# A decoder layer on one core: the cross-attention with heads on their own partitions, 64-row score products, and scores two units ahead

## The chip, the cores and the metric

The kernel runs on one core of a Trainium2 chip. Times are device microseconds of one execution. The engines are TensorE (PE), its weight loads (PEld), VectorE (DVE), ScalarE (ACT), GpSimd (POOL) and the DMA queues that SyncE (SP) starts. Each engine works through its own instructions in order; between engines there are only semaphores.

## The reference

A decoder layer for 2 rows of 512 tokens of width 128: causal self-attention with 16 heads of 8 and a relative bias, residual and layernorm; then cross-attention; residual and layernorm; a mixture of 8 experts, residual and layernorm. Only the cross-attention changes:

```python
xn = layernorm(x) * ln_g + ln_b
q = split_heads(xn @ Wq)                    # 16 heads of 64
k, v = split_heads of the halves of xn @ Wkv
mem = split_heads(memories @ Wm)            # 32 memories
k = concatenate([k, mem], axis=2)           # 544 keys
v = concatenate([v, mem], axis=2)
attn = softmax(q @ k.T * 64 ** -0.5)
out = (attn @ v) @ Wo + bo
```

## The kernel before

**Stages.** Attention A (the self-attention) takes 32 groups of 32 queries, `gg` 0 to 31, four score tiles each. Into its last groups the first steps of the cross-attention are laid: xnT of row 0, and the projections of head pair 0 and Q of pair 1. Then come 64 *units* of the cross-attention, then the experts.

**A unit.** Two heads make a pair, with 64 partitions each of the 128 of a projection. There are 8 pairs for each of 2 rows, 16 in all (`pg`), and 4 tiles of 128 queries (`it`) in each; u = 4 pg + it. A unit computes, for both heads, scores (128 x 544 in two chunks of 272, PSUM banks 0 and 1 for head 0, 2 and 3 for head 1), maximum (`max_b`), exponential with sum (`exp_b`), reciprocal (`recip_b`), normalisation, transposes of the probabilities (banks 4 and 5, the memory keys' part in bank 6), their evacuations (probT_b[0] and probTm by VectorE, probT_b[1] by ScalarE), the products with V into bank 6 (L926, L929: *PV* below; the heads use different columns of the array), and ScalarE's copy to outT_b.

**Precision.** Scores are float32r products of parts, high (rounded) and low (the rest). Before, a 128-row operand holds both parts: `k_split[k]` has for head h the high part of its keys on the head's own 64 partitions and the low part on the other 64, `q_high` holds the high part of Q on both halves, `q_low` the low part on the own half and zeros on the other. Two products over 128 rows then give q_high k_high + q_high k_low + q_low k_high. Eight products of 272 columns a unit (L781).

**Order on TensorE in a unit u** (L854 on): scores of head 0 of u+1, transposes of head 0 and 1 of u, scores of head 1 of u+1, a piece of projection of a later pair, PV of u. The projection of a pair goes through bank 7 in pieces: Q at it 3 two pairs ahead, K at it 0, V in two halves at it 1 and 2, MEM (the memories' keys and values) at it 0 through bank 6. Projections of Q and K from pair 2 on are three float32r products of 512 columns (L743 to L745).

**Who evacuates.** Q: ScalarE writes q_raw and the two own halves of q_high; VectorE copies the two other halves (L1095); GpSimd subtracts for q_low (L379). K: ScalarE writes k_raw and the two high parts, GpSimd subtracts. MEM: VectorE, six small instructions. Head 0 is normalised by GpSimd (L364), head 1 by VectorE (L1109).

**VectorE's order in unit u** (L1176 on): max of head 0 of u+1, probT_b[0] of u, probTm of u, MEM piece at it 0, max of head 1 of u+1, the two reciprocals of u+1 with the normalisation of head 1, the q_high casts at it 1, w_high at it 2. At units 0 and 32 a residual (`residual_a`, `residual_b`) and at units 0 to 2, 32 and 34 parts of layernorms are laid in. TensorE does wo_a(1) in unit 0 and 32 output products (L889) in unit 32. Pairs 1 to 4 of each row run as a loop of two trips (`Fori`) on all four engines; the others are written out.

Of the kernel before, what the change touches and what calls it, by code (L numbers as in the profile page):

```python
# [27 lines left out]
P = 128  # L28
# [28 lines left out]
B_LOOPS = 2  # L57
# [30 lines left out]
OTHER = OWN[::-1]  # L88

TOKENS = (slice(0, S), slice(M, KEYS))  # L90
MEMORIES = (slice(S, KEYS), slice(0, M))
Q, MEM, K, V = range(4)
Q_REP_PARTS = ((0, slice(0, P)), (0, slice(P, S)), (1, slice(0, S)))
A_PJ, V_PJ, G_PJ = 7, 8, 4
A_Q, A_K = 3, 6
V_MEM = 6


def decoder_layer(nc, x, ctx, wq, bq, wk, bk, wv, bv, wo, bo, rel, ln_g, ln_b, xwq, xwkv, xwm, xwo, xbo,
                  wg, we, be, out):  # L100
    with ExitStack() as stack:
# [31 lines left out]
        ctxT = sb("ctxT", [P, NB * M])  # L133
# [42 lines left out]
        q_high = [sb(f"q_high{k}", [P, 2, S], F32R) for k in range(2)]  # L176
        q_low = [sb(f"q_low{k}", [P, 2, S], F32R) for k in range(2)]
        k_split = [sb(f"k_split{k}", [P, 2, KEYS], F32R) for k in range(2)]
        q_raw, k_raw = sb("q_raw", [P, S]), sb("k_raw", [P, S])
# [3 lines left out]
        stat_b = sb("stat_b", [P, 3, 2])  # L183
# [36 lines left out]
        pe_pj, a_pj, v_pj, g_pj = sem("pe_proj"), sem("a_proj"), sem("v_proj"), sem("g_proj")  # L220
        pe_sb, v_maxb, a_expb, v_rcb, v_nb, g_nb = sem("pe_scores_b"), sem("v_max_b"), sem("a_exp_b"), sem("v_recip_b"), sem("v_norm_b"), sem("g_norm_b")
# [9 lines left out]

        passed = {name: sem(f"passed_{name}") for name in ("pool", "pe", "dve")}

        def stand_alone(eng, name):


            eng.sem_inc(passed[name])
# [5 lines left out]
        def _(sp):  # L243
# [44 lines left out]
            for b in range(NB):  # L288
                with sp.Fori(1 - b, NP // 2) as r:
                    for k in range(2):  # L290
                        sp.wait_ge(pe_pj, r * 8 + (b * 4 * NP + 4 * (k - 1)))
                        load_pair(r * 2 + k, k)
# [7 lines left out]
        def _(pool):  # L300
# [58 lines left out]
            def normalise(u, i):  # L359

                pool.wait_ge(v_rcb, u * 2 + 1)
                stand_alone(pool, "pool")
                row = prob_b[i][:, 0, :]
                pool.tensor_scalar(row, row, stat_b[:, 2, 0:1], 1.0, ALU.mult,  # L364
                                   ALU.mult).then_inc(g_nb, 1)

            def split(pg, k, j):


                pool.wait_ge(a_pj, pg * A_PJ + (A_Q if j == Q else A_K))  # L370
                for h in range(2):
                    if j == K or h == 1:
                        pool.wait_ge(g_pj, pg * G_PJ + (j + h))
                    stand_alone(pool, "pool")
                    if j == Q:
                        out, raw, high = q_low[k][OWN[h], h, :], q_raw, q_high[k][OWN[h], h, :]
                    else:
                        out, raw, high = k_split[k][OTHER[h], h, TOKENS[h]], k_raw, k_split[k][OWN[h], h, TOKENS[h]]
                    pool.tensor_tensor(out, raw[OWN[h], :], high.bitcast(F32), ALU.subtract).then_inc(g_pj, 1)  # L379
                pool.wait_ge(g_pj, pg * G_PJ + (j + 2))  # L380
# [5 lines left out]
            for gg in range(NB * G):  # L386
                if gg in X_PLUS_BO:
                    b = X_PLUS_BO.index(gg)
                    pool.wait_ge(pe_prep, 4 * b + 1)
                    pool.wait_ge(ld_b, 16 * N_LOADS_B)  # L390
                    add_bias(x_sb[b], 1)
                if gg == PIECES_0[Q] + 3:
                    split(0, 0, Q)
                if gg == PIECES_0[K] + 3:
                    split(0, 0, K)
                if gg == LN_0 + 3:
                    rsqrt(0)
                if gg == LN_1 + 3:
                    rsqrt(1)
                build(gg)  # L400
            def unit(pg, k, it, slot=None):
                u = pg * 4 + it
                if slot != NB * NU - 1:
                    normalise(u + 1, 1 - it % 2)
                if slot in SPLIT_XN:
                    b = SPLIT_XN.index(slot)
                    pool.wait_ge(v_xs, b + 1)
                    pool.tensor_tensor(xn_low[b], xnT[b][:], xn_high[b].bitcast(F32), ALU.subtract).then_inc(g_xs, 1)
                    pool.wait_ge(g_xs, b + 1)
                if it == 2 and (slot is None or slot < NB * NU - 2 * T):  # L410
                    pool.wait_ge(v_ws, pg + 1)
                    stand_alone(pool, "pool")
                    pool.tensor_tensor(w_low[k], w_pair[k][:, 0:2, :], w_high[k].bitcast(F32),
                                       ALU.subtract).then_inc(g_ws, 1)
                    pool.wait_ge(g_ws, pg + 1)
                if it < 2 and (slot is None or slot < NB * NU - T):
                    pool.wait_ge(g_nb, u + 2)
                    split(pg + 1, 1 - k, (Q, K)[it])
                if slot in (0, 1):
                    rsqrt(2 + slot)  # L420
                if slot == NU:
# [4 lines left out]
            pool.wait_ge(g_bias, 3)  # L426
            normalise(0, 0)
            for b in range(NB):
                for it in range(T):
                    unit(b * NP, 0, it, b * NU + it)  # L430
                with pool.Fori(0, B_LOOPS) as r:
                    for k in (1, 0):
                        for it in range(T):
                            unit(r * 2 + (b * NP + 2 - k), k, it)
                for p in range(2 * B_LOOPS + 1, NP):
                    for it in range(T):
                        unit(b * NP + p, p % 2, it, b * NU + p * T + it)
# [16 lines left out]
        def _(act):  # L454
# [35 lines left out]
            def piece(pg, k, j):  # L490

                act.wait_ge(pe_pj, pg * 4 + (j + 1))
                if j == Q:
                    act.activation(q_raw[:], bank[:, 7, :], ACT.Copy, scale=SCALE_B).then_inc(a_pj, 1)
                    for h in range(2):
                        act.activation(q_high[k][OWN[h], h, :], bank[OWN[h], 7, :], ACT.Copy,
                                       scale=SCALE_B).then_inc(a_pj, 1)
                if j == K:
                    copy(k_raw[:], bank[:, 7, :], a_pj)
                    for h in range(2):  # L500
                        copy(k_split[k][OWN[h], h, TOKENS[h]], bank[OWN[h], 7, :], a_pj)
# [3 lines left out]
            def exp_b(u, h, i):  # L505
                act.wait_ge(v_maxb, u * 2 + (h + 1))
                act.activation(prob_b[i][:, h, :].rearrange("p (c n) -> p c n", c=2), bank[:, 2 * h:2 * h + 2, 0:KH],  # L507
                               ACT.Exp, bias=stat_b[:, 0, h:h + 1], scale=1.0,
                               accum_out=stat_b[:, 1, h:h + 1]).then_inc(a_expb, 1)
# [12 lines left out]
            for gg in range(NB * G):  # L522
                if gg == PREP_1[1]:
                    prep_q(1, 7)
                if gg in SETUP:
# [4 lines left out]
                    else:  # L530
                        copy(ctxT[:], bank[:, 7, 0:NB * M], a_set)
# [3 lines left out]
                if gg in PIECES_0 and gg != PIECES_0[MEM]:  # L535
                    piece(0, 0, PIECES_0.index(gg))
                if gg == Q_1:
                    act.wait_ge(g_pj, 2)
                    act.wait_ge(v_pj, V_PJ)
                    piece(1, 1, Q)  # L540
                if gg + 1 < NB * G:
                    exp_a(gg + 1, 0)
                for t in range(GT):
                    if gg + 1 < NB * G and t < GT - 1:
                        exp_a(gg + 1, t + 1)
                    if gg == NB * G - 1 and t < 2:
                        exp_b(0, t, 0)
# [7 lines left out]
            def unit(pg, k, it, slot=None):  # L555

                u = pg * 4 + it
                last = slot == NB * NU - 1
                act.wait_ge(pe_trb, u * 2 + 2)
                copy(probT_b[1][:], bank[:, 5, :].rearrange("p (c n) -> p c n", n=P), a_evb)  # L560
                if not last:
                    exp_b(u + 1, 0, 1 - it % 2)
                    exp_b(u + 1, 1, 1 - it % 2)
                if slot == 3:
                    xn_evac(1)
                act.wait_ge(pe_pvb, u + 1)
                p = slot // T % NP if slot is not None else pg - pg_row[0]
                copy(outT_b[:, bass.ds(p, 1), it * P:(it + 1) * P], bank[:, 6, 0:P].unsqueeze(1), a_ob)
                if it in (0, 2) and (slot is None or slot < NB * NU - T):
                    piece(pg + 1, 1 - k, (K, None, V)[it])  # L570
                if it == 3 and (slot is None or slot < NB * NU - 2 * T):
                    piece(pg + 2, k, Q)

            pg_row = [0]
            for b in range(NB):
                pg_row[0] = b * NP
                for it in range(T):
                    unit(b * NP, 0, it, b * NU + it)
                with act.Fori(0, B_LOOPS) as r:
                    for k in (1, 0):  # L580
                        for it in range(T):
                            unit(r * 2 + (b * NP + 2 - k), k, it)
                for p in range(2 * B_LOOPS + 1, NP):
                    for it in range(T):
                        unit(b * NP + p, p % 2, it, b * NU + p * T + it)

# [26 lines left out]
        def _(pe):  # L613
# [121 lines left out]
            def project(pg, k, row, j, n):  # L735

                if isinstance(pg, int) and pg < FIRST_SPLIT:
# [606 lines left out]
```

## Time and profile before

| what | value |
|---|---|
| time, median of 3 runs | 672.92 us (667.3 to 674.33) |
| profiled execution | 673.33 us, its span 671.6 us |
| mean granted TensorE clock | 0.922 |
| busy: PE, PEld | 577.0 us (86%), 461.2 us (69%) |
| busy: DVE, ACT, POOL | 418.0 us (62%), 321.0 us (48%), 245.1 us (36%) |
| chain that ended last, share | PE 52%, DVE 26%, ACT 10%, issue 5%, DMA 4% |

The span runs from the first to the last instruction of the profiled execution; the time of that execution has 1.7 us around it. A busy time counts the records of an engine; records of TensorE overlap (each lasts some 0.27 us and more, while the next starts 0.1 us later), so rates are read from starts. The granted clock is 1.0 at 2.4 GHz and 0.5 at 1.2 GHz.

### The profile page before, as it was taken

The numbers are of one execution on the slowest core, as the hardware profiler recorded it, in microseconds if no ns is written. First come the engines' busy times: TensorE is split into PE (matmuls) and PEld (weight loads), VectorE is DVE, ScalarE is ACT, GpSimd is POOL, SyncE is SP. The second block draws the span as 40 slices with busy tenths as digits, with TensorE's granted clock in tenths as the row PEclk, the third lists the DMA queues.
The fourth block names the chain that finished last, engine by engine and source line by source line (L and its number), as shares of the span: only waits on it lengthen the run. The fifth ranks groups of instructions, "written<-read, shape, count | busy, mean of one in ns | idle before, by whom it ended". The sixth has DMA issues, their size and how long they took to land.

```text
span 671.6 us, 12560 instructions
## 1 busy us (share of the span) xinstructions
PE 577.0 (86%) x4471; PEld 461.2 (69%) x4471; DVE 418.0 (62%) x1107; ACT 321.0 (48%) x841; POOL 245.1 (36%) x256
## 2 busy tenths in 40 slices
PE   4779999998999998698898888988888988889993
PEld 2767777777766765577786767877677867779651
DVE  3224544458556446877777787665767677776257
ACT  1234344444344543465565656643556666565132
POOL 4424323235433320523432454323244334541123
PEclk9569999999999999988898999879879999999878
DMA  4755500000000000000000000000000000000001
GB/s 96 86 113 74 71 10 1 1 2 1 1 1 1 17 1 1 17 1 18 17 1 16 16 17 17 1 18 1 17 17 17 0 16 16 1 1 2 1 0 32
DMA packets 19412, 12.33 MB, mean 18 GB/s; under 512 B 2585, under 2 KB 18146, under 8 KB 19362
## 3 DMA queue, kind: packets, MB, share of 16 engines
q1 hardware_dynamic: 18962, 11.52, 9.3%
q8 instruction: 31, 0.51, 0.3%
q10 hardware_dynamic: 400, 0.15, 0.1%
q14 instruction: 19, 0.16, 0.1%
HBM read 10.47 MB, written 1.05 MB: 17 GB/s over the span
## 4 chain that ended last, share of the span: by engine, by line
PE 52%; DVE 26%; ACT 10%; issue 5%; DMA 4%; SPq 1%; POOL 1%; DVEq 0%; POOLq 0%; ACTq 0%
PE bank L615 9%; PE bank L929 7%; PE bank L781 6%; DVE q_high L1095 6%; PE bank L675 6%; PE bank L676 5%; ACT prob_b L507 5%; PE bank L715 4%; DMA q_rep<-q_scratch 4%; DVE stat_b L1099 3%; PE bank L674 3%; PE bank L926 3%; PE bank L958 3%; DVE stat_a L1031 2%; DVE probT_a L1169 2%
## 5 line engine op out<-in xcount | busy, mean ns | idle before, releaser
L486 ACT ACTIVATE prob_a<-bank,stat_a 128x32 f32<-128x32 f32 (+15 forms) x128 | 62.2, 486 | 144.9 <-DVE stat_a L1031 144.7
L1031 DVE TENSOR_REDUCE stat_a<-bank 128x1 f32<-128x32 f32 (+15 forms) x128 | 55.3, 438 | 113.9 <-PE bank L676 113.6
L507 ACT ACTIVATE prob_b<-bank,stat_b 128x544 f32<-128x544 f32 x128 | 90.9, 712 | 68.9 <-DVE stat_b L1099 68.6
L364 POOL TENSOR_SCALAR prob_b<-prob_b,stat_b 128x544 f32<-128x544 f32 x64 | 46.0, 718 | 212.0 <-DVE stat_b L1105 211.3
L1099 DVE TENSOR_REDUCE stat_b<-bank 128x1 f32<-128x544 f32 x128 | 92.0, 719 | 22.3 <-PE bank L781 21.7
L675 PE MATMUL bank<-kT,q_heads 128*128 128x288 f32 (+11 forms) x256 | 78.7, 393 | 13.4 <-POOL q_pos L348 12.9
L781 PE MATMUL bank<-k_split,q_high 128*128 128x272 f32 x256 | 86.2, 353 | 0.0
L615 PE MATMUL bank<-ident,prob_b 128*128 128x128 f32 (+1 forms) x576 | 83.5, 289 | 2.1 <-POOL prob_b L364 1.7
L335 POOL TENSOR_TENSOR q_heads<-qT,head_mask 128x512 f32<-128x512 f32 x32 | 33.7, 1054 | 124.8 <-PE bank L676 122.7
L929 PE MATMUL bank<-probT_b,v_pair 128*64 128x128 f32 x1024 | 75.3, 293 | 0.0
L676 PE MATMUL bank<-toep,q_pos 128*128 128x288 f32 (+11 forms) x256 | 74.6, 376 | 0.0
L615 PEld LDWEIGHTS bank<-ident,prob_b 128*128 128x128 f32 (+1 forms) x576 | 69.0, 145 | 6.7 <-issue 5.6
L781 PE MATMUL bank<-k_split,q_low 128*128 128x272 f32 x256 | 73.0, 302 | 0.0
L926 PE MATMUL bank<-probTm,vm_pair 64*128 64x128 f32 x128 | 31.5, 328 | 46.8 <-DVE probT_b L1185 32.2
L456 ACT ACTIVATE probT_b<-bank 128x512 f32<-128x512 f32 x64 | 38.2, 597 | 59.8 <-PE bank L615 59.5
L929 PEld LDWEIGHTS bank<-probT_b,v_pair 128*64 128x64 f32 x1024 | 58.9, 145 | 8.3 <-issue 1.3
L926 PEld LDWEIGHTS bank<-probTm,vm_pair 64*128 64x128 f32 x128 | 19.8, 193 | 64.0 <-DVE probT_b L1185 42.5
L781 PEld LDWEIGHTS bank<-k_split,q_high 128*128 128x128 f32 x256 | 52.3, 204 | 12.1 <-issue 8.2
L675 PEld LDWEIGHTS bank<-kT,q_heads 128*128 128x128 f32 x256 | 45.8, 214 | 21.1 <-issue 13.9
L676 PEld LDWEIGHTS bank<-toep,q_pos 128*128 128x128 f32 x256 | 51.1, 215 | 5.9
L781 PEld LDWEIGHTS bank<-k_split,q_low 128*128 128x128 f32 x256 | 52.4, 205 | 0.0
L615 PE MATMUL bank<-ident,prob_a 128*128 128x128 f32 (+3 forms) x320 | 50.3, 281 | 0.0
(164 smaller groups left out, 1019.3 us busy)
## 6 DMA issues: line engine op xcount, KB each, us to landing
q_rep<-q_scratch SPq DMA_DIRECT2D x8, 256.0 KB
w_pair<-in_L_xattn_Wkv SPq DMA_DIRECT2D x32, 64.0 KB, 2.0
q_rep<-q_scratch SPq DMA_DIRECT2D x8, 192.0 KB
w_pair<-in_L_xattn_Wq SPq DMA_DIRECT2D x16, 64.0 KB, 1.9
w_pair<-in_L_xattn_Wm SPq DMA_DIRECT2D x16, 64.0 KB, 2.0
x_sb<-in_x SPq DMA_DIRECT2D x2, 256.0 KB, 3.3
q_rep<-q_scratch SPq DMA_DIRECT2D x8, 64.0 KB
xwo_sb<-in_L_xattn_Wo SPq DMA_DIRECT2D x1, 512.0 KB
```

The source lines that it names most:

```text
L364: pool.tensor_scalar(row, row, stat_b[:, 2, 0:1], 1.0, ALU.mult, ALU.mult).then_inc(g_nb, 1)
L486: act.activation(prob_a[gg % 2][:, t, 0:n], bank[:, t, 0:n], ACT.Exp, bias=stat_a[:, 0, gg % 2, t:t + 1], scale=1.0, accum_out=stat_a[:, 1 ...
L507: act.activation(prob_b[i][:, h, :].rearrange("p (c n) -> p c n", c=2), bank[:, 2 * h:2 * h + 2, 0:KH], ACT.Exp, bias=stat_b[:, 0, h:h + 1 ...
L615: return pe.transpose(out, in_, ident[0:k, 0:k])
L675: pe.matmul(bank[:, t, near:n], q_heads[gg % 2][:, tile, :], kT[b][:, near:n], start=True, stop=False)
L676: pe.matmul(bank[:, t, near:n], q_pos[gg % 2][:, tile, :], toep[:, WIN - q0 + near:WIN - q0 + n], start=False, stop=True).then_inc(pe_sa, 1)
L781: last = pe.matmul(bank[:, 2 * h + c, 0:KH], q[k][:, h, it * P:(it + 1) * P], k_split[k][:, h, c * KH:(c + 1) * KH], start=(q is q_high), ...
L926: pe.matmul(bank[:, 6, 0:P], vm_pair[k][:], probTm[:], start=True, stop=False, skip_group_check=True)
L929: last = pe.matmul(bank[OWN[h], 6, 0:P], v_pair[k][:, c, OWN[h]], probT_b[h][:, c, :], start=False, stop=(c == T - 1), tile_position=(0, X ...
L1031: dve.tensor_reduce(stat_a[:, 0, gg % 2, t:t + 1], bank[:, t, 0:GI * (gg % G + 1)], AX.X, ALU.max, negate=True).then_inc(v_maxa, 1)
L1095: dve.tensor_copy(q_high[k][OTHER[h], h, :], q_raw[OWN[h], :]).then_inc(v_pj, 1)
L1099: dve.tensor_reduce(stat_b[:, 0, h:h + 1], bank[:, 2 * h:2 * h + 2, 0:KH], AX.XY, ALU.max, negate=True).then_inc(v_maxb, 1)
```

## The change

- **Operands.** `q_high`, `q_low` are [128, 512] and `k_high`, `k_low` [128, 576], each head on its own 64 partitions. k has 32 memory columns on both sides of the 512 tokens (`KEY0`, `MEM_AT`), so that each head's 544 keys are one run. q_raw, k_raw, k_split and the zeroed halves are gone.
- **Scores.** Three terms over 64 rows for each head and chunk: twelve products of 272 columns, heads alternating (head 0 on rows 0 to 63 into bank 0 or 1, head 1 on rows 64 to 127 into bank 2 or 3).
- **Order on TensorE.** Scores of both heads of u+2 stand first in unit u, then all nine transposes of u, then the piece, then PV. Scores of u+2 wait for both exponentials of u+1. Unit 1's scores are issued after attention A.
- **Pieces.** In the order Q, K, MEM, V, all through bank 7: K at it 0, MEM at it 1, V whole at it 2, Q of pg+2 at it 3. ScalarE makes q_high and k_high in one copy each; VectorE makes q_low (`scalar_tensor_tensor`) at it 0 and k_low at it 1 from bank and tile, both after the second maximum, and the six MEM instructions at it 1. GpSimd has no part in them. ctxT is stored twice, so that both heads' memory values come out on their partitions.
- **VectorE's order**: one reciprocal for both heads of u+1, max of head 0 of u+2, probT_b[0] of u, probTm of u, max of head 1 of u+2, the pieces. **GpSimd** normalises both heads. **ScalarE**: outT_b of u-1, probT_b[1] of u, both exponentials of u+2, the piece. stat_b has a buffer for each parity.
- The loops are written out on all engines, SyncE too, and the `stand_alone` semaphore increments are gone.

The core of the diff:

```diff
-def scores_b(pg, k, it, h, u=None):
-
-    if h == 0 and u is not None:
-        pe.wait_ge(a_expb, u * 2 + 1)
-    if it == 0 and h == 0:
-        pe.wait_ge(v_pj, pg * V_PJ + V_PJ)
-        pe.wait_ge(g_pj, pg * G_PJ + G_PJ)
+def scores_b(u):
+
+    pg, k, it = u // T, u // T % 2, u % T
+    if u > 0:
+        pe.wait_ge(a_expb, u * 2)
+    if it == 0:
+        pe.wait_ge(v_pj, pg * V_PJ + V_MEM)
+    tile = slice(it * P, (it + 1) * P)
+    terms = ((q_high, k_high), (q_high, k_low), (q_low, k_high))
     for c in range(2):
-        for q in (q_high, q_low):
-            last = pe.matmul(bank[:, 2 * h + c, 0:KH], q[k][:, h, it * P:(it + 1) * P],
-                             k_split[k][:, h, c * KH:(c + 1) * KH], start=(q is q_high), stop=(q is q_low))
-    last.then_inc(pe_sb, 1)
+        for n, (q, key) in enumerate(terms):
+            for h in range(2):
+                keys = slice(KEY0[h] + c * KH, KEY0[h] + (c + 1) * KH)
+                last = pe.matmul(bank[:, 2 * h + c, 0:KH], q[k][OWN[h], tile], key[k][OWN[h], keys],
+                                 start=(n == 0), stop=(n == 2))
+                if c == 1 and n == 2:
+                    last.then_inc(pe_sb, 1)
...
+# TensorE, piece(pg, j)
+    if j == Q:
+        if pg > 0:
+            pe.wait_ge(a_pj, pg * A_PJ)
+        pe.wait_ge(ld_pair[k], (pg // 2 + 1) * 64)
+        project(pg, Q)
+    if j == K:
+        pe.wait_ge(v_pj, pg * V_PJ + V_Q)
+        project(pg, K)
     if j == MEM:
+        pe.wait_ge(v_pj, pg * V_PJ + V_K)
...
     if j == V:
+        pe.wait_ge(v_pj, pg * V_PJ + V_PJ)
...
+# TensorE, unit(u)
+    if u + 2 < NB * NU:
+        scores_b(u + 2)
     for h in range(2):
+        pe.wait_ge(g_nb, 2 * u + h + 1)
         for c in range(T):
...
+    if u == 0:
+        pe.wait_ge(v_pj, V_PJ + V_Q)
+        wo_a(1)
+        pe.wait_ge(v_za, 2)
...
+    if pg + 1 < NB * NP:
+        if it < 3:
+            piece(pg + 1, (K, MEM, V)[it])
+        elif u != 3 and pg + 2 < NB * NP:
+            piece(pg + 2, Q)
...
+# VectorE, piece(pg, j)
     if j == Q:
         dve.wait_ge(a_pj, pg * A_PJ + 1)
-        for h in range(2):
-            dve.tensor_copy(q_high[k][OTHER[h], h, :], q_raw[OWN[h], :]).then_inc(v_pj, 1)
+        dve.scalar_tensor_tensor(out=q_low[k][:], in0=bank[:, 7, :], scalar=SCALE_B, in1=q_high[k][:].bitcast(F32),
+                                 op0=ALU.mult, op1=ALU.subtract).then_inc(v_pj, 1)
+    if j == K:
+        dve.wait_ge(a_pj, pg * A_PJ + 2)
+        dve.tensor_tensor(k_low[k][:, M:M + S], bank[:, 7, :], k_high[k][:, M:M + S].bitcast(F32),
+                          ALU.subtract).then_inc(v_pj, 1)
...
+# VectorE, unit(u)
+    if u + 1 < NB * NU:
+        recip_b(u + 1)
+    if u + 2 < NB * NU:
+        max_b(u + 2, 0)
     dve.wait_ge(pe_trb, u * 2 + 1)
     dve.tensor_copy(probT_b[0][:], bank[:, 4, :].rearrange("p (c n) -> p c n", n=P)).then_inc(v_evb, 1)
     dve.wait_ge(pe_trb, u * 2 + 2)
     dve.tensor_copy(probTm[:], bank[0:2 * M, 6, P:2 * P]).then_inc(v_evm, 1)
+    if u + 2 < NB * NU:
+        max_b(u + 2, 1)
+    if it < 2 and pg + 1 < NB * NP:
+        piece(pg + 1, (Q, K)[it])
+    if it == 1 and pg + 1 < NB * NP:
+        piece(pg + 1, MEM)
...
+# GpSimd
+def normalise(u):
+    pool.wait_ge(v_rcb, u + 1)
     for h in range(2):
+        row = prob_b[u % 2][:, h, :]
+        pool.tensor_scalar(row, row, stat_b[:, u % 2, 2, h:h + 1], 1.0, ALU.mult,
+                           ALU.mult).then_inc(g_nb, 1)
...
+# ScalarE, unit(u)
+    if u > 0:
+        out_b(u - 1)
     act.wait_ge(pe_trb, u * 2 + 2)
     copy(probT_b[1][:], bank[:, 5, :].rearrange("p (c n) -> p c n", n=P), a_evb)
+    if u + 2 < NB * NU:
+        exp_b(u + 2, 0)
+        exp_b(u + 2, 1)
+    if u == 3:
+        xn_evac(1)
+    if it in (0, 2) and pg + 1 < NB * NP:
+        piece(pg + 1, (K, None, V)[it])
+    if it == 3 and pg + 2 < NB * NP:
+        piece(pg + 2, Q)
```

## Rows read from the trace of the kernel before

**Rows 1.** Stages: window, length, busy us (instructions) by engine, PEclk, DMA share, GB/s.

```profile
270.00:628.00 358.00, 308.36 (x2604) 264.09 (x2603) 259.80 (x617) 203.53 (x483) 140.00 (x142) 0.94 0.04 11
440.60:447.40 6.80, 6.71 (x36) 6.15 (x37) 3.36 (x8) 2.48 (x7) 1.45 (x2) 0.50 0.07 19
567.00:588.00 21.00, 18.11 (x166) 15.20 (x163) 16.48 (x38) 13.21 (x32) 9.01 (x10) 1.00 0.01 1
```

**Rows 2.** Timeline, TensorE, one head pair: start us, length us, instruction [idle before, releaser].

```profile
567.18 0.39 PE L781 MATMUL bank<-k_split,q_high 128*128 128x272 f32 x1
...
568.66 0.31 PE L752 MATMUL bank<-ctxT,w_pair 128*128 128x32 f32 x2
...
569.23 0.30 PE L615 MATMUL bank<-ident,prob_b 128*64 128x128 f32 x1
...
576.80 0.40 PE L781 MATMUL bank<-k_split,q_high 128*128 128x272 f32 x1
577.04 0.29 PE L781 MATMUL bank<-k_split,q_low 128*128 128x272 f32 x1
...
577.41 1.15 PE L615 MATMUL bank<-ident,prob_b 128*128 128x128 f32 x9
...
581.88 0.46 PE L926 MATMUL bank<-probTm,vm_pair 64*128 64x128 f32 x2 [2.37 <-DVE probT_b L1185]
582.26 1.09 PE L929 MATMUL bank<-probT_b,v_pair 128*64 128x128 f32 x16
...
585.47 0.47 PE L743 MATMUL bank<-q_rep 128*128 128x512 f32 x1
...
586.32 0.49 PE L926 MATMUL bank<-probTm,vm_pair 64*128 64x128 f32 x2
...
587.76 0.39 PE L781 MATMUL bank<-k_split,q_high 128*128 128x272 f32 x1
```

**Rows 3.** Timeline, VectorE, the third unit of that pair.

```profile
577.52 2.83 DVE L1095 CAST q_high<-q_raw 64x512 fp32r<-64x512 f32 x2
580.27 0.71 DVE L1099 TENSOR_REDUCE stat_b<-bank 128x1 f32<-128x544 f32 x1
580.90 0.67 DVE L1185 COPY probT_b<-bank 128x512 f32<-128x512 f32 x1
581.50 0.27 DVE L1191 COPY probTm<-bank 64x128 f32<-64x128 f32 x1
581.70 0.71 DVE L1099 TENSOR_REDUCE stat_b<-bank 128x1 f32<-128x544 f32 x1
```

**Rows 4.** Timeline, ScalarE, copy and two exponentials back to back.

```profile
574.65 0.60 ACT L456 ACTIVATE probT_b<-bank 128x512 f32<-128x512 f32 x1
575.15 0.71 ACT L507 ACTIVATE prob_b<-bank,stat_b 128x544 f32<-128x544 f32 x1
...
575.83 0.71 ACT L507 ACTIVATE prob_b<-bank,stat_b 128x544 f32<-128x544 f32 x1
576.43 0.21 ACT L507 ACTIVATION_READ_ACCUMULATOR prob_b<-bank,stat_b 128x1 f32 x1
```

**Rows 5.** Groups by shape, 330 to 600 us: count, busy us, mean ns, idle.

```profile
L364 POOL TENSOR_SCALAR prob_b<-prob_b,stat_b 128x544 f32<-128x544 f32 x48 | 34.5, 718 | 139.0 <-DVE stat_b L1105 138.6 <-POOL q_low L379 0.2 <-POOL rstd L356 0.2
...
L1074 DVE TENSOR_TENSOR z<-bank,x 128x512 f32<-128x512 f32 x1 | 0.7, 691 | 7.5 <-PE bank L889 7.5
```

**Rows 6.** The same for VectorE in 640 to 672 us.

```profile
L1278 DVE SCALAR_TENSOR_TENSOR z<-bank,coef,z 128x128 f32<-128x128 f32 x24 | 8.1, 336 | 0.1
...
L1291 DVE TENSOR_TENSOR z<-bank,z 128x128 f32<-128x128 f32 x8 | 2.2, 279 | 3.4 <-PE bank L992 3.3
```

**Rows 7.** Timeline, TensorE: end of attention A, first PV, a wait at 440 us.

```profile
265.52 0.43 PE L715 MATMUL bank<-probT_a,v_sb 128*32 128x128 f32 x8 [0.33 <-ACT probT_a L456]
...
271.52 0.46 PE L926 MATMUL bank<-probTm,vm_pair 64*128 64x128 f32 x2 [0.43 <-DVE k_split L1090]
...
440.69 0.76 PE L926 MATMUL bank<-probTm,vm_pair 64*128 64x128 f32 x2 [2.37 <-DVE probT_b L1185]
```

## What the change is predicted to do

> **What bounds the kernel now.** I read the page first, then busy time by stage, then instructions in order of time inside one head pair, then groups by shape. Cross-attention fills 270 to 628 us of the 671.6 us span [rows 1], and TensorE is busy in 308 us of those 358. That share doesn't make it the bound: it falls short of a floor by waits, and it runs part of the time at half clock. In one pair at full clock [rows 1, 2] the first score product of the first query tile starts at 567.18 and that of the next pair at 587.76, so four units (one query tile, two heads each) take 20.6 us. The reader is to see one long hole in it: after the scores of 576.80, TensorE stands 2.37 us until 581.88. The releaser is VectorE's copy of probT_b, and [rows 3] show why it is late: the two q_high casts took 2.83 us on VectorE, and the maximum, the copy at 580.90 and what follows came behind them. So the pair is bound by latency: what each engine does in its order, and not by a full engine. A change pays only where it shortens such a chain.
>
> **What the change takes away.** On ScalarE each pair loses a raw and two half-width evacuations for Q and for K (0.59 us for a whole one, as the 0.60 of probT_b in [rows 4]) and keeps one of each. VectorE loses the two casts (2.83 a pair) and one of two normalisations a unit; GpSimd now normalises both rows. GpSimd's second row costs 0.72 us more a unit [rows 5]. I cost it at nothing: the reciprocal of a unit is taken one whole unit (over 4 us) before its transposes, and 2 x 0.72 fits in it. With no such lead it would cost 0.72 x 64 = 46 us. The loops of two trips are written out; at 0.01 of the DMA engines' time [rows 1] I see nothing for the instruction fetch to collide with, and price it at 0.
>
> **What it adds, and a unit walked through.** Time zero is the first score product of unit u+2. Before, a unit has 8 products of 128 rows in two groups of four. Now it has 12 of 64 rows, in six pairs whose members lie on different rows of the array and go to different banks. No row of before shows two products on different rows at once. What rows show is that a first product after a change of array shape costs 0.24 and the next ones 0.12 [rows 2] (576.80, 577.04, then the transposes at 577.41), and that products on different columns go together: 16 records of 128 columns fill 1.09 us [rows 2], 0.11 for two, as much as the transposes take for each one (9 in 1.15). Two bounds: six steps, 0.24 + 5 x 0.125 = 0.86, or twelve, 0.24 + 11 x 0.125 = 1.6. I take six, since the column case is the nearest. The Trainium skill, "TensorE: Matmul & The Clock Gate", Part 3, says that matmuls on different row groups run at the same time; by it the sum is the one taken here, and the trace can't show it. The same notes, "TensorEngine Tiling (Array Packing)", Key Properties, say that a change of tiling mode drains the engine. That agrees with the 0.24 of 576.80. It speaks against this change: 64-row products are a third shape in a unit.
>
> Scores then give way to full-width transposes, one more change of shape: first transpose at 0.93, second at 1.15, the rest 0.11 apart (8 x 0.11 = 0.88, from 1.15 - 0.27 in [rows 2]), all nine issued by 2.0 and readable at 2.2. VectorE: maximum of head 0 from 1.06 (both heads end together now), copy 0.63 later, probTm at 2.3, maximum of head 1 from 2.5 to 3.2, by the spacings 0.63, 0.60, 0.20 and 0.71 of [rows 3]. ScalarE: copy from 2.2, exponentials from 2.7 and 3.4, their last part read at 4.2 (0.50 from copy to exponential, 0.68 to the next, 0.81 to the end of its last record, in [rows 4]). The next scores wait for that: 4.25. In between TensorE does its PV products, from 2.85 for 1.44 (586.32 to 587.76 in [rows 2]) to 4.3. So a unit with nothing else takes 4.3, set by ScalarE and by PV alike.
>
> The four units of a pair then differ:
> - it 3 (Q of two pairs ahead): 585.47 to 586.32 is 0.85, inside the hole. 4.3.
> - it 2 (V in one piece): eight records of 128 columns at the 0.11 of the transposes, from 2.0, and some 0.15 for the change of shape: 3.0 + 1.44 = 4.45.
> - it 0 (K): a new wait. The product needs bank 7 free, so it waits for q_low, which VectorE makes behind the second maximum, from 3.15. It is 0.69 as the bank-and-tile form of [rows 5]; with the multiplication 0.06 more (estimate, 336 against 279 ns in [rows 6]). K starts at 3.95, PV at 4.8, next scores at 6.25. Behind K in TensorE's queue stands the PV, and behind it the next scores; so 1.9 us of TensorE are lost.
> - it 1 (MEM): the same with k_low, at 3.87; MEM takes 0.57 (568.66 to 569.23), with a fresh start 0.65; PV at 4.5, next scores at 5.95. VectorE's six small pieces end at about 5.95 too.
>
> Sum 4.3 + 4.45 + 6.25 + 5.95 = 20.95, against 20.6. **The expected gain goes into two stalls of 1.9 us in place of one of 2.4:** VectorE is off the path for 2.8 us and on it again through q_low and k_low, each behind a maximum and each with a product, the PV and the scores in line behind it. Over 14 ordinary pairs: +5.
>
> **The ends.** The first PV comes 6.0 us after the last piece of attention A (265.52 to 271.52, [rows 7]). Now the scores of unit 1, two maxima, two exponentials and the scores of unit 2 stand ahead of it (0.96 + take_out, to about 3.6), then q_low at 3.9, wo_a 0.95, the residual 0.7 and K, unsplit, 0.9: 10.3, so +4.3. Unit 32 waits for q_low ahead of the output products: +1. The last two units have neither scores nor exponentials: 3.4 each by the walk (0.98 + 0.3 + 0.6 + 1.44), -2. In attention A, ScalarE loses some 4 us of evacuations and GpSimd four q_low and k_split pieces, while VectorE gets waits at the head of two groups; bounds -5 and +2, I take -2.5.
>
> **The clock.** The stage stood at 0.94 of full clock [rows 1]: 0.06 x 2 x 358 = 43 us at 1.2 GHz in place of 2.4. At 440.6 to 447.4 the granted clock is 0.50, and [rows 7] show TensorE's 2.37 us wait that ended as it began. The same wait at 581.88 was followed by no fall. What it costs: 358 - 16 x 20.6 = 28, less 7 for the output products and 5 for the layernorms, leaves 16. With two waits of 1.9 in place of one of 2.4 I expect falls somewhat rarer: -4. Bounds: none left, -16, or one after most of the waits (+25: the 16 become 41).
>
> Total: 671.6 + 5 + 4.3 + 1 - 2 - 2.5 - 4 = 673.4 of span, and 1.7 around it as in the profiled run (673.33, 0.4 above the median 672.92): **675 us**, no change that can be told.
>
> **Rivals.**
> - Products one after another (slower; 0.20). If 64-row products don't overlap, twelve steps take 0.75 us more than six, and transposes, copies and exponentials all stand behind them: 64 x 0.75 = 48, 723 us. Weight loads one by one at 0.11 would do nearly as much (12 x 0.11 against 0.86, some +0.55: 710). It decides from 0.1 us a unit up (6 us). For it: no row shows the opposite. Against: columns overlap.
> - The clock stays up (faster; 0.22). Shorter waits leave no falls: 12 us below the forecast, 663. For it: the one shape that precedes falls goes. Against: waits double in number.
> - The clock falls at both stalls (slower; 0.10): 25 + 4 more than the forecast, 704.
> - The K and MEM waits don't come on the path, because TensorE runs ahead of VectorE less than I walked (faster; 0.05): -2 x 1.6 a pair, -45: 630. Against it stands the order in the code.
>
> **How the numbers follow.** The forecast has 0.43 and spans 665 to 685, mine to the error of the walk (0.3 us a pair is 5 us) and of attention A. Range: up to the double falls and down to the clock that stays up, 656 to 706; the serial case and the missing waits, some 0.2 together, lie outside. About 1% (6.7 us) is what a measurement of this kernel tells from no change. Faster by over 1% (under 666): 0.22 + 0.05 and a little of the forecast, 0.29. Slower (over 680): 0.20 + 0.10 and a little, 0.35. Same: 0.36.
>
> **What would show it.** In the profile after: twelve score records in pairs with starts a few ns apart (right) or 0.12 apart (the serial rival); units of about 6.2, 6.0, 4.4 and 4.3 us; TensorE idle ahead of K behind q_low and ahead of MEM behind k_low, near 1.9 each; VectorE and ScalarE both less busy in the stage; the granted clock near 0.95. Wrong would be: units all of one length (then the waits are hidden), or a unit of 5 us or more with no piece in it (then a chain was missed, such as GpSimd's two normalisations).

## The result, and the profile after

The changed kernel takes 694.54 us in the median (693.7 to 696.8), against 673.62 us before (the median of four runs; the 672.92 ahead of the prediction has three of them): a ratio of 1.033, with a 95% interval of 1.026 to 1.041. It is slower. The prediction's 675 us was 20 too low; its range of 656 to 706 held the time, and "slower by over 1%" had 0.35, less than "the same" (0.36).

The profiled execution took 696.8 us, with a span of 694.0 against 671.6. First comes the page of the kernel after: busy time by engine, and the granted clock in 40 slices.

```profile
PE 582.6 (84%) x4727; PEld 451.8 (65%) x4727; DVE 349.8 (50%) x975; ACT 278.6 (40%) x777; POOL 205.7 (30%) x256
...
PEclk8669999999999996898898999889988988899986
```

VectorE has 68 us less to do than before (349.8 against 418.0), ScalarE 42 less, GpSimd 39 less, and the kernel is slower all the same. Busy engines were not the limit.

The stages, with the same columns as [rows 1]: all units from the first PV of pair 1 (308.0) to that of pair 15 (638.7), then the start of the cross-attention, then two of its units at full clock.

```profile
308.00:638.70 330.70, 282.40 (x2510) 228.66 (x2509) 169.82 (x418) 145.31 (x376) 90.69 (x127) 0.90 0.04 11
265.80:280.70 14.90, 10.00 (x51) 6.90 (x50) 7.30 (x22) 3.49 (x9) 1.98 (x3) 0.50 0.00 0
397.00:409.00 12.00, 8.61 (x87) 6.63 (x85) 7.33 (x19) 5.13 (x13) 3.74 (x5) 1.00 0.00 1
```

The same stretch of units before the change:

```profile
298.70:611.60 312.90, 271.17 (x2281) 232.23 (x2281) 229.52 (x528) 182.61 (x433) 125.94 (x128) 0.94 0.04 11
```

It took 312.9 us at a mean clock of 0.94. Now it is 330.7 at 0.90. Next, one part of a pair on TensorE: the transposes and K of it 0, then it 1 and the beginning of it 2.

```profile
397.09 1.20 PE L559 MATMUL bank<-ident,prob_b 128*128 128x128 f32 x9
399.98 0.50 PE L688 MATMUL bank<-q_rep 128*128 128x512 f32 x1 [1.70 <-DVE q_low L997]
...
402.32 0.39 PE L728 MATMUL bank<-k_high,q_high 64*128 64x272 f32 x2
402.55 0.29 PE L728 MATMUL bank<-k_low,q_high 64*128 64x272 f32 x2
...
403.04 0.29 PE L728 MATMUL bank<-k_high,q_low 64*128 64x272 f32 x2
403.27 1.20 PE L559 MATMUL bank<-ident,prob_b 128*128 128x128 f32 x9
406.17 0.41 PE L705 MATMUL bank<-ctxT,w_pair 128*128 128x32 f32 x2 [1.70 <-DVE k_low L1001]
...
406.87 0.48 PE L847 MATMUL bank<-probTm,vm_pair 64*128 64x128 f32 x2
...
408.31 0.40 PE L728 MATMUL bank<-k_high,q_high 64*128 64x272 f32 x2
```

The reader is to see three things. The score records come two and two (x2), six steps, the first of 0.23 us and the others of 0.12 to 0.13. K (399.98) waited 1.70 us for q_low, and MEM (406.17) 1.70 us for k_low. And from score to score it 1 takes 408.31 - 402.32 = 5.99 us. VectorE in it 0, where q_low is fifth in line:

```profile
397.19 0.72 DVE L1020 TENSOR_REDUCE stat_b<-bank 128x1 f32<-128x544 f32 x1 [1.01 <-PE bank L728]
397.83 0.68 DVE L1098 COPY probT_b<-bank 128x512 f32<-128x512 f32 x1
398.43 0.27 DVE L1100 COPY probTm<-bank 64x128 f32<-64x128 f32 x1
398.63 0.70 DVE L1020 TENSOR_REDUCE stat_b<-bank 128x1 f32<-128x544 f32 x1
399.26 0.67 DVE L997 SCALAR_TENSOR_TENSOR q_low<-bank,q_high 128x512 fp32r<-128x512 f32 x1
...
403.38 0.72 DVE L1020 TENSOR_REDUCE stat_b<-bank 128x1 f32<-128x544 f32 x1 [2.86 <-PE bank L728]
```

After q_low and two small instructions (not shown, done at 400.52) it stands idle for 2.86 us until the next maximum can start: VectorE is late once and idle after it. Then the unit with MEM in another pair, where the clock falls:

```profile
313.26 0.41 PE L705 MATMUL bank<-ctxT,w_pair 128*128 128x32 f32 x2 [1.69 <-DVE k_low L1001]
...
314.21 0.79 PE L847 MATMUL bank<-probTm,vm_pair 64*128 64x128 f32 x2
314.94 1.97 PE L850 MATMUL bank<-probT_b,v_pair 128*64 128x128 f32 x16
...
318.50 2.14 PE L559 MATMUL bank<-ident,prob_b 128*128 128x128 f32 x9
```

After the wait of 1.69 us the records grow long (sixteen PV records 1.97 us in place of 1.09, nine transposes 2.14 in place of 1.20), and from its PV to the next unit's it is 7.25 us, where it is 4.42 at full clock. The granted clock is 0.50 from 313.7 to 320.4. Between units 4 and 60 there are 28 such waits and 11 falls, each of which begins within 1.6 us of the end of a wait: 68 us at half clock. Before the change there were 8 falls in the same units, each beside one of the waits of 2.4 to 2.5 us, and 37 us at half clock.

Where the 22.4 us of span came from, by starts of PV (L926 before, L847 after):

| stretch | before | after | change |
|---|---|---|---|
| up to the last piece of attention A | 265.7 | 265.8 | +0.2 |
| from there to the first PV | 5.9 | 14.9 | +9.0 |
| first PV to that of unit 4 | 27.2 | 27.3 | +0.1 |
| unit 4 to unit 60 | 312.9 | 330.7 | +17.8 |
| unit 60 to unit 63 | 14.5 | 13.4 | -1.2 |
| unit 63 to the end | 45.5 | 41.9 | -3.6 |

### The profile page after: what moved, and what is told of

Its sections match the earlier page's. It is cut to its first block, busy times and chain, and to the rows that moved or that the text cites. A ratio compares the mean times of both kernels' runs of the same rounds, so it can differ in the third digit from the quotient of the medians.

```text
span 694.0 us, 11921 instructions
## 1 busy us (share of the span) xinstructions
PE 582.6 (84%) x4727; PEld 451.8 (65%) x4727; DVE 349.8 (50%) x975; ACT 278.6 (40%) x777; POOL 205.7 (30%) x256
## 3 DMA queue, kind: packets, MB, share of 16 engines
HBM read 10.47 MB, written 1.05 MB: 17 GB/s over the span
## 4 chain that ended last, share of the span: by engine, by line
PE 67%; DVE 22%; DMA 5%; issue 2%; ACT 2%; SPq 1%; POOL 1%; POOLq 0%; DVEq 0%; ACTq 0%
PE bank L850 11%; PE bank L728 10%; PE bank L559 10%; DVE stat_b L1020 6%; PE bank L619 5%; PE bank L620 5%; PE bank L847 4%; DMA q_rep<-q_scratch 4%; PE bank L659 4%; PE bank L618 3%; DVE probT_b L1098 3%; PE bank L711 2%; DVE stat_a L945 2%; PE bank L872 2%; DVE probT_a L1081 2%
## 5 line engine op out<-in xcount | busy, mean ns | idle before, releaser
L353 POOL TENSOR_SCALAR prob_b<-prob_b,stat_b 128x544 f32<-128x544 f32 x128 | 90.4, 719 | 219.5 <-DVE stat_b L1026 219.2
L559 PE MATMUL bank<-ident,prob_b 128*128 128x128 f32 (+1 forms) x576 | 87.1, 303 | 0.0
L850 PE MATMUL bank<-probT_b,v_pair 128*64 128x128 f32 x1024 | 80.2, 306 | 0.0
L850 PEld LDWEIGHTS bank<-probT_b,v_pair 128*64 128x64 f32 x1024 | 63.0, 152 | 8.8 <-issue 2.2
L728 PE MATMUL bank<-k_high,q_high 64*128 64x272 f32 x256 | 48.2, 372 | 2.4 <-ACT prob_b L458 2.4
L337 POOL TENSOR_TENSOR q_pos<-q_rep,head_mask 64x512 f32<-64x512 f32 x32 | 42.5, 1327 | 23.3 <-DMA q_rep<-q_scratch 22.0
L1098 DVE COPY probT_b<-bank 128x512 f32<-128x512 f32 x64 | 43.7, 683 | 8.2 <-PE bank L559 8.2
L559 PEld LDWEIGHTS bank<-ident,prob_a 128*128 128x128 f32 (+3 forms) x320 | 38.1, 135 | 9.4 <-issue 2.1
L411 ACT ACTIVATE outT_b<-bank 128x128 f32<-128x128 f32 x64 | 18.2, 284 | 64.0 <-PE bank L850 63.8
L728 PE MATMUL bank<-k_high,q_low 64*128 64x272 f32 x256 | 40.8, 314 | 0.0
```

Of the source, the lines that this page charges most:

```text
L353: pool.tensor_scalar(row, row, stat_b[:, u % 2, 2, h:h + 1], 1.0, ALU.mult, ALU.mult).then_inc(g_nb, 1)
L411: act.activation(out, in_, ACT.Copy).then_inc(done, 1)
L559: return pe.transpose(out, in_, ident[0:k, 0:k])
L728: last = pe.matmul(bank[:, 2 * h + c, 0:KH], q[k][OWN[h], tile], key[k][OWN[h], keys], start=(n == 0), stop=(n == 2))
L850: last = pe.matmul(bank[OWN[h], 6, 0:P], v_pair[k][:, c, OWN[h]], probT_b[h][:, c, :], start=False, stop=(c == T - 1), tile_position=(0, X ...
L1098: dve.tensor_copy(probT_b[0][:], bank[:, 4, :].rearrange("p (c n) -> p c n", n=P)).then_inc(v_evb, 1)
```

## The experiments

All start from the changed kernel unless the text says otherwise. Theory: two places in VectorE's order (q_low and k_low behind the second maximum) make two holes (waits) on TensorE, and the clock falls behind them. Rivals: the 64-row products and their changes of shape cost the time, or GpSimd's two normalisations do, or the clock falls for some other reason.

### e1: q_low and k_low ahead of the first maximum

```diff
     if u + 1 < NB * NU:
         recip_b(u + 1)
+    if it < 2 and pg + 1 < NB * NP:
+        piece(pg + 1, (Q, K)[it])
     if u + 2 < NB * NU:
         max_b(u + 2, 0)
...
-    if it < 2 and pg + 1 < NB * NP:
-        piece(pg + 1, (Q, K)[it])
```

> The changed kernel, with one thing moved: VectorE makes q_low (it 0) and k_low (it 1) right behind the reciprocal and ahead of the first maximum, where it stands idle for the scores, and no longer behind the second maximum. Theory (the two stalls of some 1.9 us, and the clock that falls behind them): the units of 6.15 and 5.99 us come down to about 4.4 and 4.5, a pair to 17.7 us from 20.9 at full clock, 50 us less over 16 pairs; with no TensorE wait over 1 us left in a pair, the 68 us at half clock between unit 4 and unit 60 shrink to under 20, some 20 us more. 694 goes to 625 to 645. Rival (64-row products, their changes of shape and the written-out loops cost the time): the stalls only move to another wait, and the time stays over 680.

Measured: 609.08 us, a ratio to the kernel before of 0.909 (0.902 to 0.917). Both units have lost their holes; the units between 4 and 60 take 4.34 to 4.41 us, a pair 17.5 (only the one up to unit 32's PV, with the output products, takes 12.5). TensorE around it 0 and it 1 (the piece at 462.02 is K, at 466.51 MEM), and the stage from unit 4 to unit 60:

```profile
462.02 0.48 PE L688 MATMUL bank<-q_rep 128*128 128x512 f32 x1
...
463.11 0.46 PE L847 MATMUL bank<-probTm,vm_pair 64*128 64x128 f32 x2
...
464.52 0.40 PE L728 MATMUL bank<-k_high,q_high 64*128 64x272 f32 x2
...
465.47 1.20 PE L559 MATMUL bank<-ident,prob_b 128*128 128x128 f32 x9
466.51 0.31 PE L705 MATMUL bank<-ctxT,w_pair 128*128 128x32 f32 x2
...
467.45 0.46 PE L847 MATMUL bank<-probTm,vm_pair 64*128 64x128 f32 x2 [0.27 <-ACT probT_b L411]
...
468.86 0.40 PE L728 MATMUL bank<-k_high,q_high 64*128 64x272 f32 x2
```
```profile
297.40:551.30 253.90, 245.75 (x2508) 203.52 (x2508) 170.16 (x420) 143.49 (x380) 91.46 (x127) 1.00 0.05 14
```

Nothing on any engine got faster; two instructions changed places. The clock stands at 1.00 over the whole stage, and TensorE is busy 246 of 254 us. The gain on the changed kernel is 85 us, and the time lies 16 under the 625 that I had as the lowest: the clock gave 31 us in the stage and not the 20 I had put for it (e3), and the start became 3.8 us shorter, which I had not counted.

### e7 and e8: one of the two alone

```diff
-    if it < 2 and pg + 1 < NB * NP:
-        piece(pg + 1, (Q, K)[it])
+    if it == 1 and pg + 1 < NB * NP:      # e7: only k_low stays late (e8: it == 0)
+        piece(pg + 1, (Q, K)[it])
```

with the other one moved as in e1.

> The changed kernel with q_low alone moved ahead of the first maximum (it 0); k_low stays behind the second. Theory (two holes, each worth its own 1.6 us at full clock, and each able to bring the clock down): a pair 4.4 + 6.0 + 4.4 + 4.4 = 19.2 at full clock, 27 us less over 16 pairs, and up to 20 us more from the clock: 645 to 670. Rival (the two holes hide each other, as MEM waits for k_low, which waits for K): less than 15 us saved by this one.

> The changed kernel with k_low alone moved (it 1); q_low stays behind the second maximum. Theory: as with q_low alone, a pair 6.15 + 4.4 + 4.4 + 4.4 = 19.3 at full clock, 645 to 670, and the two gains add up to that of e1_early_split except for what the clock does. Rival (they hide each other): less than 15 us.

Measured: e7 658.53 us (0.980, interval 0.972 to 0.989), e8 650.35 us (0.968, 0.960 to 0.976). Against 694.5 that is 36 and 44 less, together 80, and both together gave 85: the two holes do not hide each other. At full clock a pair takes 19.15 us in e7 (5.96 for the unit with MEM) and 19.3 in e8 (6.15 for the one with K). What differs more is the clock, from unit 4 to unit 60 of each:

```profile
301.90:603.20 301.30, 273.20 (x2508) 223.89 (x2508) 171.39 (x420) 143.66 (x380) 91.38 (x127) 0.91 0.04 12
```
```profile
303.70:593.10 289.40, 260.91 (x2510) 213.69 (x2509) 168.53 (x418) 145.06 (x376) 91.06 (x127) 0.95 0.04 12
```

With the hole ahead of MEM alone the mean clock is 0.91, with the one ahead of K alone 0.95. The wait is 1.7 us in both. What follows it differs: MEM's products are two records of 32 columns and two of 128, K's are three of 512. Whether that is the reason was not tested.

### e3: the same waits, with the holes filled

```diff
     if pg + 1 < NB * NP:
+        if it < 2 and u % NU:
+            pe.wait_ge(v_evm, u + 1)
+            for _ in range(3):
+                pe.matmul(bank[:, 6, 2 * P:4 * P], ident[:], xnT[0][:, 0:2 * P], start=True, stop=True, skip_group_check=True)
         if it < 3:
             piece(pg + 1, (K, MEM, V)[it])
```

> The changed kernel with useless work in the two holes: at it 0 and it 1 (not in units 0 and 32) TensorE waits for probTm's copy and then makes three fp32 products of 256 columns into an unused part of bank 6, some 1.3 us, ahead of K or MEM. Nothing else is changed and no wait is taken away, so every engine has as much to do as before or more. Theory (the clock falls behind the holes and that costs about 13 us more than before the change): the granted clock between units 4 and 60 goes from 0.86 on average to 0.97 or more, the pairs of 23.9 us to 21 to 21.3, and 694 goes to 665 to 678. Rival (the clock falls for another reason, such as the share of 64-row or transposing instructions): the clock stays under 0.90 and the time goes up by 0 to 10 us.

Measured: 666.46 us, 0.993 (0.989 to 0.997). TensorE does more and useless work, K and MEM start no earlier, and the kernel is 28 us faster than without it.

```profile
425.87 1.56 PE L834 MATMUL bank<-xnT,ident 128*128 128x256 f32 x6 [0.47 <-DVE probTm L1104]
427.10 0.56 PE L688 MATMUL bank<-q_rep 128*128 128x512 f32 x1
...
432.11 1.56 PE L834 MATMUL bank<-xnT,ident 128*128 128x256 f32 x6 [0.46 <-DVE probTm L1104]
433.51 0.30 PE L705 MATMUL bank<-ctxT,w_pair 128*128 128x32 f32 x2
```
```profile
301.80:603.50 301.70, 285.30 (x2666) 232.49 (x2665) 168.21 (x418) 145.06 (x376) 91.04 (x127) 1.00 0.04 12
```

The six records at L834 are the filling. A pair takes 21.05 us, all but the one with unit 32 and the last, 0.13 more than the 20.92 of an undisturbed pair after the change, and the clock is 1.00 (it was 0.90 without the filling, not the 0.86 from which I expected it to rise). So the holes bring the clock down: with them filled no fall is left in the stage. It also gives the price: 301.7 less 14 x 0.13 is 299.9 us at full clock against the 330.7 measured, 31 us for the clock between units 4 and 60.

### e2: the heads' products in turn

```diff
-    for n, (q, key) in enumerate(terms):
-        for h in range(2):
+    for h in range(2):
+        for n, (q, key) in enumerate(terms):
```

> The changed kernel with the twelve score products in another order: all three terms of head 0, then of head 1, in each chunk, so that neighbours lie on the same rows of the array. Theory (pairs on different rows go together and that is worth 0.75 us a unit): products step 0.12 us one by one, at best one pair overlaps where the heads change; a unit gets 0.5 to 0.75 us longer, 62 units 31 to 47 us, less what a changed rhythm does to the clock: 715 to 745. Rival (TensorE or its weight loads take turns anyway, or the array looks far enough ahead): within 5 us of 694.

Measured: 699.04 us, 1.041 (1.034 to 1.049), 4.5 us above the changed kernel, whose own interval of 1.026 to 1.041 touches it. The full-clock units are the same to 0.02 us. The scores of one unit:

```profile
384.77 0.40 PE L728 MATMUL bank<-k_high,q_high 64*128 64x272 f32 x2
385.00 0.30 PE L728 MATMUL bank<-k_low,q_high 64*128 64x272 f32 x2
...
385.50 0.30 PE L728 MATMUL bank<-k_high,q_low 64*128 64x272 f32 x2
```

In the program the first product of head 1 stands behind three of head 0. On the chip it started within 10 ns of the first (x2 at 384.77: 384.769 and 384.779). So the order in the program was not what put them side by side, and this run could not price the overlap. The stage from unit 4 to unit 60 takes 336.9 us at a clock of 0.88 in place of 330.7 at 0.90; as the units at full clock are the same, that difference is the clock's.

### e5: really one head after the other, from e1

```diff
     for h in range(2):
+        if h == 1:
+            pe.wait_ge(pe_sb, 2 * u + 1)
         for c in range(2):
             for n, (q, key) in enumerate(terms):
```

> The kernel of e1_early_split with the products of the two heads really kept apart: all six of head 0, a wait for them to be finished, then the six of head 1. (In e2_heads_in_turn products of different heads still started within 10 ns of each other.) Theory (one head after the other costs 0.75 us in steps, the wait for the last result 0.3 us more, and transposes, copy and exponentials stand behind it): units go from 4.37 to 5.4 us, 62 units 64 to 68 us, 609 goes to 673 to 680. Rival (the scores have slack inside a unit): under 640.

Measured: 679.09 us, 70 more than e1. Units take 5.40 to 5.50 us in place of 4.34 to 4.41.

```profile
448.10 0.39 PE L730 MATMUL bank<-k_high,q_high 64*128 64x272 f32 x1
...
448.84 0.29 PE L730 MATMUL bank<-k_high,q_low 64*128 64x272 f32 x1
449.18 0.39 PE L730 MATMUL bank<-k_high,q_high 64*128 64x272 f32 x1
...
449.91 0.28 PE L730 MATMUL bank<-k_high,q_low 64*128 64x272 f32 x1
450.12 1.20 PE L559 MATMUL bank<-ident,prob_b 128*128 128x128 f32 x9
```

Each head's six take six steps, and from the first to the transposes it is 2.02 us in place of 0.95 (464.52 to 465.47 in e1). 0.75 of the 1.07 are steps, the rest is the wait between the heads. The unit grows by the same 1.05: scores have no slack in it. The steps alone make 64 x 0.75 = 48 us (an estimate; this run has the wait between the heads as well), so without the overlap most of the 62 us by which e1 is faster than the kernel before would be gone.

### e4: head 1 normalised by VectorE again

```diff
 # VectorE, recip_b(u)
+    dve.wait_ge(v_rcb, u + 1)
+    dve.tensor_scalar(prob_b[u % 2][:, 1, :], prob_b[u % 2][:, 1, :], stat_b[:, u % 2, 2, 1:2], None, ALU.mult).then_inc(v_nb, 1)
```

with GpSimd left with head 0.

> The changed kernel with head 1 normalised by VectorE again, right behind its reciprocal, and head 0 by GpSimd. Theory (GpSimd's second row is hidden by the lead of two units, and VectorE has 1 us of idle time there): the same time within 4 us. Rival (two rows one after another on GpSimd hold up the transposes): 0.7 us a unit less, 650.

Measured: 696.25 us, 1.037 (1.030 to 1.045), 1.7 us from the changed kernel, inside the spread of both. GpSimd's second row costs nothing that can be told here.

### e6: the memories' product beside the scores, from e1

```diff
-    pe.matmul(bank[:, 6, 0:P], vm_pair[k][:], probTm[:], start=True, stop=False, skip_group_check=True)
     for c in range(T):
         for h in range(2):
-            ..., start=False, stop=(c == T - 1), ...
+            ..., start=(c == 0), stop=False, ...
+    last = pe.matmul(bank[:, 6, 0:P], vm_pair[k][:], probTm[:], start=False, stop=True, skip_group_check=True)
```

> The kernel of e1_early_split with the product of the memories' values moved behind the sixteen PV records, next to the scores, which have the same shape of 64 rows by 128 columns. One change of shape less a unit. Theory (a change costs some 0.1 to 0.15 us, and TensorE's own work of 4.3 us is what a unit of 4.37 us waits for, with ScalarE's chain just behind at 4.25): 0.05 to 0.1 us a unit, 3 to 7 us, 602 to 606. Rival (ScalarE's chain sets the unit): 609, within 2 us.

Measured: 603.69 us, 0.899 (0.894 to 0.904): 5.4 us less than e1, and the best of all here. Units take 4.18 to 4.30 us (one 4.39) in place of 4.34 to 4.41, and the expectation of 0.05 to 0.1 us a unit was too low.

```profile
456.57 1.09 PE L849 MATMUL bank<-probT_b,v_pair 128*64 128x128 f32 x16
457.60 0.48 PE L851 MATMUL bank<-probTm,vm_pair 64*128 64x128 f32 x2
457.87 0.40 PE L728 MATMUL bank<-k_high,q_high 64*128 64x272 f32 x2
```

From the last piece of PV to the scores, one change of shape has gone. In [rows 2] the same work, from L926 to the scores, took 1.44 us, and in e1 1.41 (463.11 to 464.52); here it is 1.30 (456.57 to 457.87).

### e9: the kernel before, with its two casts apart

```diff
-    if projects and it == 1:
-        piece(pg + 1, 1 - k, Q)
+    if projects and it in (1, 2):
+        piece(pg + 1, 1 - k, Q, heads=(it - 1, ))
```

> The kernel before, with VectorE's two q_high casts of a pair (2.83 us in a row at the end of it 1) set apart: one at the end of it 1, one at the end of it 2. Theory (that kernel too lost its time to one place in VectorE's order, the 2.4 us hole of TensorE, and to the clock that fell behind it): the hole shrinks to about 1 us, half of it moves to the next unit where VectorE has some slack, a pair gets 1 to 1.5 us shorter, 16 to 24 us in all, and most of the 38 us at half clock between units 4 and 60 goes, some 12 us more: 635 to 655. Rival (the second cast makes a hole of its own in the next unit): 663 to 675.

Measured: 660.07 us, 0.980 (0.973 to 0.987), 12 us less; I had expected 17 at least.

```profile
509.40 0.46 PE L926 MATMUL bank<-probTm,vm_pair 64*128 64x128 f32 x2 [1.07 <-DVE probT_b L1185]
...
512.20 0.39 PE L781 MATMUL bank<-k_split,q_high 128*128 128x272 f32 x1 [1.32 <-DVE q_high L1095]
```
```profile
302.50:601.90 299.40, 257.65 (x2281) 219.62 (x2281) 217.45 (x528) 182.35 (x433) 126.20 (x128) 0.99 0.04 12
```

The hole of 2.37 us of [rows 2] has become one of 1.07 behind the copy and one of 1.32 ahead of the scores, which wait for the second cast. So a pair takes 20.57 us, as long as before: in the steady pair the rival was right. But the mean clock went from 0.94 to 0.99, with two falls left in place of eight, and that is the whole gain. The stage from unit 4 to unit 60 takes 299.4 us in place of 312.9. The edit did one thing more than move a cast: the second cast now runs where GpSimd makes no k_split, and takes 0.42 us in place of 1.41 (the last section has the rows). The 2.83 us of [rows 3] that made the hole were two casts beside GpSimd's k_split.

## Why the prediction was right and wrong

**What bounds the kernel: right.** The chain of each engine's order decided, not the amount of work. e1 removes no instruction and takes 85 us.

**The walk of a unit: right.** Predicted 6.25, 5.95, 4.45 and 4.3 us for it 0 to 3; the full-clock pairs after the change show 6.15, 5.98, 4.42 and 4.37, together 20.92 against 20.95. K waited for q_low and MEM for k_low, 1.70 us each (1.9 predicted for the gap between products, of which 0.2 is the length of the last transposes). That the gain of fewer casts would go into these two stalls was right, and e7 and e8 show each.

**Products side by side: right.** Taken from columns to rows of the array without a row to show it; e5 gives the price of the rival, 0.75 us a unit in steps. That rival had 0.20 and ended at 723. (Its side case, weight loads one by one, has a slip: 12 x 0.11 is 0.46 above 0.86 and not 0.55, which makes 704 and not 710.)

**GpSimd's second normalisation at nothing: right** (e4).

**The clock: this is the step that failed.** I took "falls somewhat rarer: -4", since two waits of 1.9 us replace one of 2.4. Between units 4 and 60 the falls went from 8 to 11, the time at half clock from 37 to 68 us and the mean clock from 0.94 to 0.90. The cost there was about 17 us before (an estimate: 312.9 less 14 pairs of 20.57, and less 8 for the output products, parts of layernorms and a shorter last pair) and 31 us after (e3). In place of -4 stands +14, between the forecast and the bound of +25 that the rival "the clock falls at both stalls" was made of; it had 0.10 and 704 us. The reasoning looked at the length of single waits, and had one row of a wait with a fall and one of the same wait without. A single wait was indeed followed by a fall less often (11 falls on 28 waits, before 8 on the 13 waits of 2.4 us), but there are twice as many waits, and 9 of the 11 falls lasted 6.8 us, of the 8 before only 3. With the wait ahead of MEM alone (e7) the clock is 0.91.

**The ends: the start was undersized.** From the last piece of attention A to the first PV I had 10.3 us; it was 14.9, with the clock at 0.50 all through. The clock fell at 265.9, as attention A ended, and so ahead of the waits of this stretch: 2.44 us for the exponentials, 1.60 for q_low, 0.85 for the residual.

```profile
270.34 0.59 PE L728 MATMUL bank<-k_high,q_high 64*128 64x272 f32 x2 [2.44 <-ACT prob_b L458]
```

Before the change the same stretch saw no fall. In e1, where a part of it is at full clock and the wait for q_low is gone, it is 11.1 (263.1 to 274.2). How much of the missing 4.6 us is the clock was not separated. Attention A gained nothing (+0.2 in place of -2.5), unit 32 grew by 0.95, of which 0.7 is what every unit with K grew by (+1 predicted on top of the pairs), and the last units gave 1.2 in place of 2. The experts' 3.6 us were not foreseen; they hold 15 us at half clock in place of 23.

The sum as it should have been: +5 for 14 pairs, as predicted, +14 for the clock in them, -1 for what else lies between units 4 and 60 (an estimate), +9 for the start, -1 and -4 for the ends: 22, as measured (22.4).

**Luck.** The time lay in the range because the range reached up to more falls, not because they were expected. And of the 0.35 for "slower", 0.20 stood on products one after another, which the trace after the change shows not to be so.

## What to carry to other kernels

When work is moved between engines, write down for each product in a strict queue which instruction it waits for, and where that one stands in its engine's own order: here two instructions behind a maximum, with 2.9 us of idle time behind them, cost 85 us. Put small work that frees a bank where its engine would stand idle for the bottleneck. And price a wait of TensorE twice, once for its length and once for the half clock behind it: here filling the waits with useless products gained 28 us, and splitting a wait of 2.4 us in two of 1.1 to 1.3 gained 12.

## What was unexpected of the hardware

- Float32r products on different rows of the array start together even when three others stand between them in the program (e2, within 10 ns).
- The granted clock fell to 0.50 behind waits of TensorE of 1.7 us (after, at 313.7; e7), and was 0.99 on average with waits of 1.1 and 1.3 us (e9), where two falls are left, at 418.4 and 469.6, each beside such waits. The same wait of 1.7 us also passed without a fall (after, 397 to 409), so its length alone does not decide; what does was not settled. "TensorE: Matmul & The Clock Gate" of the Trainium skill, section "Why this matters for your kernels", says to leave no idle gaps of TensorE between bursts of matmuls, and means longer ones than these. By this trace that is not enough: the longest wait between units 4 and 60 after the change is 1.70 us.
- One change of array shape less a unit goes with units shorter by 0.10 to 0.19 us (e6 against e1), of which 0.11 is in PV itself (1.41 to 1.30). That the change of shape is the reason is argued: e6 also changes which product comes last.
- VectorE's cast of 64 x 512 took 1.41 us with GpSimd at work on k_split and 0.42 without (both in e9, at 506.35 and 511.65; between units 4 and 60 all but one of the casts at it 1 took 1.38 to 1.43, and all at it 2 0.42):

```profile
506.20 1.27 POOL L379 TENSOR_TENSOR k_split<-k_raw,k_split 64x512 fp32r<-64x512 f32 x1 [0.29 <-POOL prob_b L364]
...
506.35 1.41 DVE L1095 CAST q_high<-q_raw 64x512 fp32r<-64x512 f32 x1
...
507.65 1.26 POOL L379 TENSOR_TENSOR k_split<-k_raw,k_split 64x512 fp32r<-64x512 f32 x1 [0.18 <-POOL k_split L379]
...
511.65 0.42 DVE L1095 CAST q_high<-q_raw 64x512 fp32r<-64x512 f32 x1
```
